# Flamingo layer, mixture of experts: eight experts in one pass with a ring of weight buffers, and the gather joined tile by tile with addition, layer norm and turning

**Trace summary.** One profiled execution on the slowest core, in us unless ns is written; L12 is line 12 of the kernel. 1 busy time (PEld: TensorE's weight loads), 2 busy tenths in 40 slices (PEclk: granted clock), 3 DMA queues, 4 the chain that ended last, 5 costly groups with the idle time before them and its releaser, 6 DMA issues. The chain is left out here.

```text
span 2432.1 us, 36759 instructions
## 1 busy us (share of the span) xinstructions
PE 1687.7 (69%) x11760; PEld 959.9 (39%) x11760; DVE 1582.3 (65%) x6662; ACT 941.4 (39%) x1795; POOL 238.5 (10%) x227
## 2 busy tenths in 40 slices
PE   6865400791827888862397890399999999975874
PEld 3544200251725555442265470233333343333553
DVE  5699999897658888736210102577777776617983
ACT  1444322450014666621120210246666666642331
POOL 2000000000000000003200005000000000004662
PEclk9866555795958999975598995689999999997997
DMA  3111110342010000004602402703222221000001
GB/s 125 57 50 56 61 58 27 99 172 89 22 45 10 10 1 10 2 0 146 226 19 74 143 17 78 165 2 79 44 67 34 44 44 23 1 14 23 1 1 35
DMA packets 92803, 132.18 MB, mean 54 GB/s; under 512 B 11720, under 2 KB 69634, under 8 KB 91230
## 3 DMA queue, kind: packets, MB, share of 16 engines
q1 hardware_dynamic: 74932, 100.32, 14.7%
q10 hardware_dynamic: 14640, 22.28, 2.6%
q0 software_dynamic: 3072, 7.53, 1.0%
HBM read 87.57 MB, written 43.40 MB: 54 GB/s over the span
## 5 line engine op out<-in xcount | busy, mean ns | idle before, releaser
L1216 DVE CUSTOM_DVE_ANT_0 xam_junk<-xam_s,xa_mask_q 128x512 bf16<-128x512 f32 x512 | 339.5, 689 | 151.1 <-PE xam_s L1121 150.0
L1289 ACT ACTIVATE xam_exp<-xam_s 128x512 f32<-128x512 f32 x512 | 301.3, 598 | 185.0 <-PE xam_s L1155 173.0
L1121 PE MATMUL xam_s<-xa_kT,xa_qT 96*128 96x512 bf16 x512 | 201.4, 396 | 13.2 <-DVE xam_max L1216 13.0
L1152 PE MATMUL xam_s<-xa_qT,xa_kT 99*128 99x512 bf16 x512 | 196.7, 384 | 8.6 <-ACT xam_exp L1289 8.4
L1155 PE MATMUL xam_s<-xa_mask_k,identb 128*128 128x512 bf16 x512 | 195.3, 381 | 0.0
L450 DVE TENSOR_TENSOR_SCAN cost<-m,cost,dist_chunk 128x33 f32<-128x33 f32 x576 | 164.0, 285 | 0.2 <-issue 0.2
L368 PE MATMUL ps_d<-xnT,ctxT 128*32 128x112 f32 (+4 forms) x3168 | 103.3, 302 | 71.1 <-ACT x_sb L518 37.7
L1216 DVE CUSTOM_DVE_ANT_0 l0m_junk<-l0m_s,l_tri_q 128x128 bf16<-128x128 f32 (+3 forms) x256 | 118.7, 488 | 44.7 <-PE l0m_s L1121 42.0
L1743 PE MATMUL ex_up<-ex_xT,ex_w 128*128 128x512 f32 x256 | 119.3, 625 | 27.1 <-DVE ex_xT L1775 17.4
L1168 PE MATMUL xam_o<-xam_exp,xa_vt 128*32 128x512 f32 x1024 | 137.1, 605 | 0.0
L368 PEld LDWEIGHTS ps_d<-xnT,ctxT 128*32 128x32 f32 x3168 | 91.4, 159 | 106.7 <-ACT x_sb L518 47.7
(11 more groups left out here) (328 smaller groups left out, 3561.9 us busy)
## 6 DMA issues: line engine op xcount, KB each, us to landing
xa_kT<-keys_d SPq DMA_DIRECT2D x96, 128.0 KB, 4.5
dist_chunk<-dist SPq DMA_DIRECT2D x36, 264.0 KB
values_d<-kv_values SPq DMA_DIRECT2D x16, 512.0 KB, 2.7
ex_w<-L_ffn_W ACTq DMA_DIRECT2D x8, 1024.0 KB, 16.5
ex_w<-L_ffn_W SPq DMA_DIRECT2D x8, 1024.0 KB, 16.2
xa_mask<-mask_BxSxS_ik SPq DMA_DIRECT2D x4, 2048.0 KB, 12.2
xa_vt<-values_d SPq DMA_DIRECT2D x16, 512.0 KB, 6.5
keys_d<-kv_keys SPq DMA_DIRECT2D x16, 384.0 KB, 2.5
```

Source lines behind the costliest of these rows:

```text
L1121: nc.tensor.matmul(ps1[n % 2][:, 0:w], qT[0:STK, slot(g, h), qt * P:(qt + 1) * P], kT[0:STK, slot(g, h), f * 512:f * 512 + w], start=True, ...
L1152: nc.tensor.matmul(o[:, q0:512], kT[:, slot(g, h), kt * P:(kt + 1) * P], qT[:, slot(g, h), q0:512], start=True, stop=False)
L1216: nc.vector.tensor_tensor_reduce(junk[:, n % NJ, 0:w], ps1[n % 2][:, 0:w], heads.bias_q(g, qt, f), 1.0, NEG * 4, ALU.add, ALU.max, mx[:, g ...
L1289: nc.scalar.activation(ebuf[at % NE][:, q0:512], ps2[at % 2][:, q0:512], ACT.Exp).then_inc(exped, 1)
```

**Timings so far.**

| what | us |
|---|---|
| median of 3 runs (lowest, highest) | 2434.87 (2434.17, 2436.52) |
| the profiled execution, its own time | 2433.99 |
| its span in the profile | 2432.1 |
| busy in the span: TensorE, VectorE, ScalarE, GpSimd | 1687.7, 1582.3, 941.4, 238.5 |

**Reference program.**

```python
capacity = int(math.ceil(CAPF * N / E))              # 512 rows per expert, N = 2048, E = 8
gates = jax.nn.softmax((flat @ Wgate).astype(jnp.float32), -1).astype(flat.dtype)
_, top_inds = jax.lax.top_k(gates, TOPK)              # two experts per token
exp_in = jnp.zeros((E, capacity, d), flat.dtype).at[e_flat, p_eff].set(flat[t_flat], mode='drop')
hmid = jax.nn.gelu(jnp.einsum('ecd,edf->ecf', exp_in, W1) + b1[:, None, :], approximate=False)
exp_out = jnp.einsum('ecf,efd->ecd', hmid, W2) + b2[:, None, :]
moe = jnp.zeros((N, d), flat.dtype).at[t_flat].add(exp_out[e_flat, p_g] * gate[:, None])
return x + moe.reshape(Bb, Tt, d)
...
x = x + jnp.tanh(g_ffn[0]) * _L0_ffn_ref(_layernorm(x, axis=-1), ...)
x = x + jnp.tanh(g_xattn[1]) * _L1_xattn_ref(_layernorm(x, axis=-1), ctx_1024, ctx_1024, mask, ...)
x = x + jnp.tanh(g_ffn[1]) * _L1_ffn_ref(_layernorm(x, axis=-1), ...)
```

**Patch.**

1. **Experts.** The loop of two turns is gone: eight experts stand in one block, with the same work in the same order on TensorE. A new class `Experts` holds the four sets of weight buffers. The sets of experts 0 and 1 are allocated before `route`, whose SyncE loads them behind the FFN's loads and ahead of the FFN's stores; those of experts 2 and 3 are loaded at the start of the experts' block, and those of expert i+4 behind the store of the output of expert i. All loads are SyncE's; ScalarE issues none. VectorE's copy of the turned rows doesn't wait for the weights; `sums` does.
2. **Gather.** One block `gather` takes the place of the gather, of `gated_add` and of the layer norm and turning of the cross-attention. The units are ordered by tile, both choices of a tile one after the other. After the second, VectorE adds to `x_sb`, computes the tile's statistics, and after every fourth tile normalises four tiles; TensorE turns them and ScalarE copies them to `hT`. Both gates are loaded at the start of that block.
3. **Cross-attention.** `wq`, the mask, the first keys and values, `wo` and the row of ones are loaded by SyncE inside `attend`, and TensorE waits for `wq` and `wo` before the first projection.
4. **Output.** `ffn_tiles` stores `x_sb` in five pieces of 4, 4, 4, 3 and 1 tiles, each behind the addition of its last tile; the block at the end of the program is gone.

```diff
-def route(nc, d, h2T, hn, xs, slots, gates, sent, ffn):
+def route(nc, d, h2T, hn, xs, slots, gates, sent, ffn, weights):
...
                 ffn.load(sp)
+                for ex in range(weights.early):
+                    weights.load(sp, ex)
                 ffn.store(sp)
...
+class Experts:
     NE = 4
...
+    def load(self, sp, ex):
+        i, d = ex % self.NE, self.d
+        sp.dma_start(self.w1[i][:, :, :], d["L0_ffn_W1"][ex].rearrange("(h p) n -> p h n", p=P)).then_inc(self.got[i], 16)
+        sp.dma_start(self.b1[i][:, :], d["b1_epc"][ex]).then_inc(self.got[i], 16)
+        sp.dma_start(self.w2[i][:, :, :], d["L0_ffn_W2"][ex].rearrange("(c p) n -> p c n", p=P)).then_inc(self.got[i], 16)
+        sp.dma_start(self.b2[i][:, :], d["L0_ffn_b2"][ex, :].partition_broadcast(P)).then_inc(self.got[i], 16)
...
-        with nc.Fori(0, NEXP // NE) as turn:
...
+                load_rows(0)
+                load_rows(1)
+                for ex in range(weights.early, NE):
+                    weights.load(sp, ex)
+                for i in range(NEXP):
+                    if i + 2 < NEXP:
+                        load_rows(i + 2)
+
+                    sp.wait_ge(summed, (i + 1) * ST)
+                    sp.dma_start(ys[i * CAP:(i + 1) * CAP, :].rearrange("(t p) k -> p t k", p=P),
+                                 yr[:, i % 2, :, :]).then_inc(stored[i % 2], 16)
+                    if i + NE < NEXP:
+                        weights.load(sp, i + NE)
...
-                    dve.wait_ge(got[0], 64)
-                    keep(0)
...
+def gather(nc, d, x_sb, y_sb, ident, ys, slots, gates, came, hT, xgate):
...
-        units = [(t, c) for c in range(2) for t in range(NT)]
+        units = [(t, c) for t in range(NT) for c in range(2)]
...
+                def normalise(g):
+                    q = slice(4 * g, 4 * g + 4)
+                    dve.wait_ge(averaged, 4 * g + 4)
+                    nc.vector.tensor_scalar(std[:, q], mv[:, q, 1], EPS, None, ALU.add).then_inc(varied, 1)
+                    dve.wait_ge(rooted, g + 1)
+                    nc.vector.reciprocal(rstd[:, q], std[:, q]).then_inc(inverted, 1)
+                    dve.wait_ge(inverted, g + 1)
+                    for t in range(4 * g, 4 * g + 4):
+                        nc.vector.tensor_scalar(y_sb[:, t, :], x_sb[:, t, :], mv[:, t, 0:1], rstd[:, t:t + 1],
+                                                ALU.subtract, ALU.mult).then_inc(normed, 1)
...
+                    if c:
+                        if t == 0:
+                            dve.wait_ge(gated, 2)
+                        dve.wait_ge(added, n + 1)
+                        nc.vector.scalar_tensor_tensor(x_sb[:, t, :], y_sb[:, t, :], gate[:, 0:1], x_sb[:, t, :],
+                                                       ALU.mult, ALU.add).then_inc(joined, 1)
+                        dve.wait_ge(joined, t + 1)
+                        nc.vector.bn_stats(stats[:, t, :], x_sb[:, t, :]).then_inc(stated, 1)
+                        dve.wait_ge(stated, t + 1)
+                        nc.vector.bn_aggr(mv[:, t, :], stats[:, t, :]).then_inc(averaged, 1)
+                        if t % 4 == 3:
+                            normalise(t // 4)
...
+        sp.dma_start(self.wq[:], self.d["wqT"].rearrange("(h p) n -> p h n", p=P)).then_inc(self.weights, 16)
         self.load_mask(sp, 0)
         self.load_step(sp, 0)
+        sp.dma_start(self.wo[:], self.d["woT"].rearrange("(h p) n -> p h n", p=P)).then_inc(self.weights, 16)
...
+        if p == 0:
+            pe.wait_ge(self.weights, 32)
...
+            for a, z in ((0, 4), (4, 8), (8, 12), (12, NT - 1), (NT - 1, NT)):
+                sp.wait_ge(added, z)
+                sp.dma_start(rows_out[:, a:z, :], x_sb[:, a:z, :]).then_inc(stored, 16)
```

More of the change, by code:

```diff
@@ new lines, in _ @@
+            @block.tensor
+            def _(pe):
+                for g in range(groups):
+                    pe.wait_ge(normed, 4 * g + 4)
+                    for h in range(DH):
+                        n = g * DH + h
+                        if n >= 4:
+                            pe.wait_ge(kept, n - 3)
+                        for q in range(4):
+                            last = nc.tensor.transpose(ps[n % 4][:, q * P:(q + 1) * P],
+                                                       y_sb[:, 4 * g + q, h * P:(h + 1) * P], ident[:, :])
+                        last.then_inc(turned, 1)
@@ new lines, in _, with moe @@
+                for g in range(groups):
+                    q = slice(4 * g, 4 * g + 4)
+                    act.wait_ge(varied, g + 1)
+                    nc.scalar.activation(std[:, q], std[:, q], ACT.Sqrt).then_inc(rooted, 1)
+                    for h in range(DH):
+                        n = g * DH + h
+                        act.wait_ge(turned, n + 1)
+                        nc.scalar.copy(hT[:, h, g * 512:(g + 1) * 512], ps[n % 4][:, :]).then_inc(kept, 1)
+        nm.clear()
+def moe(nc, d, x_sb, y_sb, ident, sent, came, wgu_d, wd_d, hT, xgate):
@@ L1857, in moe @@
         vecs = es.enter_context(nc.sbuf_tensor("moe_vecs", [P, 2, DH], F32))
+        weights = Experts(nc, es, d, 2)
         with ExitStack() as es1:
@@ L1872, in moe @@
                              scale=vecs[:, 0, :], bias=vecs[:, 1, :])
-            route(nc, d, h2T, hn, xs, slots, gates, sent, FfnWeights(nc, es1, d, wgu_d, wd_d, ident))
-        experts(nc, d, y_sb, ident, vecs, xs, ys, slots, gates, came)
-    gated_add(nc, d, "g_ffn", 0, x_sb, y_sb)
+            route(nc, d, h2T, hn, xs, slots, gates, sent, FfnWeights(nc, es1, d, wgu_d, wd_d, ident), weights)
+        experts(nc, d, ident, vecs, xs, ys, weights)
+        gather(nc, d, x_sb, y_sb, ident, ys, slots, gates, came, hT, xgate)
 class CrossHeads(Heads):
@@ L2222, in tensor, with fp4_ffn @@
             last.then_inc(self.turned, 1)
-def fp4_ffn(nc, d, x_sb, ident, wgu_d, wd_d):
+def fp4_ffn(nc, d, x_sb, ident, wgu_d, wd_d, out):
     with ExitStack() as es:
@@ L2247, in fp4_ffn, with ffn_tiles @@
         with ExitStack() as e0:
[L2248 to L2251 removed]
+            ffn_tiles(nc, Names(nc, e0, "ffb"), x_sb, xn, wgu, wd, gate, ident, came, out)
+def ffn_tiles(nc, nm, x_sb, xn, wgu, wd, gate, ident, came, out):
     NH4, LEAD4, HALF = 4, 4, FI // 2
```

329 lines of the change are left out of this document (151 added, 178 removed).

**Estimate beforehand.** Idle stretches beside the experts' product, each on the path that sets the end, were taken as the bound. Gains of 13.8 + 29.1 + 13.4 + 5.3 = 61.6 us from 2433.99, plus 0.9 for the median, gave 2373 us; range 2361 to 2389.

**After the run.** New time over old: 0.974, so faster.

The changed kernel takes 2371.74 us (median of 4 runs, 2369.96 to 2373.56), the kernel before 2434.55 (4 runs, 2434.17 to 2436.52): a ratio of 0.974, 95% interval 0.9724 to 0.9757, 63 us less. The forecast was 2373. The profiled execution has a span of 2369.6 us against 2432.1.

| stretch (us) | before | forecast | after |
|---|---|---|---|
| start to the first load of an expert's rows | 1184.25 | 1184.25 | 1182.55 |
| to the ups of expert 1 | 39.0 | 25.2 | 25.0 |
| to the end of the last sum | 241.8 | 212.65 | 212.6 |
| to the first gather | 5.6 | 5.6 | 5.1 |
| to the first scores of the cross-attention | 93.1 | 79.7 | 83.7 |

A forecast was written before the change was run, and what follows sets the result against it.

The forecast's parts named there:

- The first expert: From the first load of expert rows to the ups of expert 1: 39.0 us falls to 25.2, 13.8 us gained.
- The end of the first turn: From the ups of expert 1 to the last sum, in one pass: 241.8 us falls to 212.65, 29.1 us gained.
- rival of a late ring: At 205 GB/s, rows of the experts come 4.1 us late, four times: 2389 us; chance 0.07.
- Gather to first scores: From gather to first cross-attention scores: 93.1 us shortened by 13.4, with `wo` what is late next.
- The output: From the last addition to the program's end: 11.2 us falls to 5.9, 5.3 us gained.
- gathers slowed by VectorE: In the gather block, gathers take 1185 ns beside busy VectorE, 6 us more: 2379 us; chance 0.14, including the lock.
- mutual lock: In the gather block, GpSimd and VectorE lock each other out, 41 us more: 2414 us; chance 0.02 within 0.14.
- Loads faster: Cross-attention loads come faster than thought, so only the ones' landing counts: 2365 us; chance 0.11.
- Early loads not hidden: Early expert weight loads make the FFN's stores or the scatters end up to 13 us later: 2386 us; chance 0.04.

**Why the prediction was right.**

The four mechanisms are the ones that the runs show; that the total came out within 1.3 us is in part luck. The gains of the four terms are 14.0, 29.2, 9.4 and 6.3 us for the forecast 13.8, 29.1, 13.4 and 5.3, together 58.9 for 61.6: the third is 4 us too large and the fourth 1 too small. Most of the rest was made up by stretches that the forecast left as they were.

1. *The first expert*: 25.0 for 25.2. Each row of the sum holds: rows 3.90 (1186.45 - 1182.55) for 3.87, turning 1.97, ups 16.18 for 15.9. The run without early weights splits the gain into 6.7 and 7.3. The early loads were hidden: the first load of rows is no later than before (1182.55 for 1184.25), nor than without them (1181.95), within the scatter.
2. *The end of the first turn*: 212.6 for 212.65. Nothing waits; the margin was taken as 2 us and is 0.9 to 1.4. The rival of a late ring was near in bytes: 2.1 MB more bring it about. Its price was set too low, since each wait also costs the clock: 30 us for 20 us of waiting. Nor does its 4.1 us follow from its own terms: 3.3 MB at 205 GB/s take 16.1 us, with 2.5 to land and 13.9 of cover 4.7 are left, so 2392, above the range.
3. *Gather to first scores*: 83.7 for 79.7. The mechanism was right (what is late next is `wo`, as the run with `wo` second shows), the sizes were short in four places. VectorE ends 49.2 us after the first gather, forecast 47.7: a group of four tiles takes it 11.1 us (33.3 for the last three, 1439.81 to 1473.09), not 10.6, against 10.8 for eight gathers of GpSimd, so its lag adds up over the groups. The hand-over, from the last copy to the first load, is 2.8 us for 2.4 (the block has twelve semaphores to clear, not eleven). `wo` lands 17.2 us after the first load for 15.5. And the projection at the low clock takes 3.67 us where 1.97 stood at a granted clock of 1.00, 1.7 more and not 1.0, with 11.9 from there to the scores for 11.2. These are 1.5, 0.4, 1.7 and 0.7 us; turning and copying took 0.3 less than their 2.9, which leaves the 4.0. The clock in the stretch of the projection is 0.50, as it is all through the gather:

```profile
1497.00:1501.00 4.00, 3.67 (x16) 3.49 (x16) 0.23 (x1) 0.00 (x0) 0.00 (x0) 0.50 1.02 139
```

4. *The output*: 4.9 for 5.9. The last piece lands 1.7 us after its issue, not 0.4 + 2.5; the clears take 3.2 for 2.97.

The rest of the balance is 1.7 us ahead of the experts, 1.4 from the first scores to the last addition, and 0.5 between experts and gather. The first two can't be told from scatter: over the runs the start lies between 1180.7 and 1186.2, and the stretch from the scores to the last addition takes 855.8 to 857.9 us. The 0.5 goes with the experts' block, since it is gone in the run with two turns (5.6).

Of the rivals, *gathers slowed by VectorE* is true in kind and small: 1048 ns each for 999, 1.6 us in all, and 1011 when ScalarE normalises. A mutual lock is excluded: VectorE was busy 26 of 32 us and GpSimd kept 1.35 us per gather (41.84 us for 31). The Trainium skill (SBUF — State Buffer, Who interferes with whom) has descriptors starved beside instructions in a two-port mode; no run here shows it. *Loads faster* is wrong in the other direction. *Early loads not hidden*, up to 13 us, is excluded by the start of the rows.

**What to carry to other kernels.**

When two stages are joined, list the loads of the next one by when they are wanted first, and put the first wanted first: moving one weight ahead of 3.4 MB in a queue was worth 7 us, and moving all loads into the stage before 10, net of the 6.5 that they cost that stage. In a ring, ask for the small thing that is wanted soon ahead of the large ones that are wanted late. And price a wait of some 5 us in the midst of TensorE's products at more than its length: the clock that it loses comes on top, 2.3 us for each of four here.

**What the runs showed of the hardware that was not expected.**

- A wait of 4.6 to 5.6 us in the midst of dense products was followed by a granted clock of 0.50 to 0.57 over some 4 us, 0.75 to 1.00 over the next 4, and 1.00 after that; four such waits cost 9.3 us beyond their 19.8.
- 4.0 MB of loads beside the gathers raised a gather's median time to landing from 2.8 to 4.0 us and the block by 6.5. With ScalarE normalising 4.0 us were left of that, and neither smaller pieces spread over the block nor half the bytes brought back more than 0.7 us: with half the bytes the first eight gathers were as late as before.
- The same work ahead of the experts ended up to 2.6 us apart (1181.4 to 1184.0) in the profiles of kernels that differ only behind it, and up to 5.5 us (1180.7 to 1186.2) where the place of buffers or the early loads differ too; a gain of 2 or 3 us is read from the stage, not from the time.
